# Scatter indices of a mixture-of-experts layer held in two buffers instead of one

### What is the reference?

```python
capacity = max(1, int(CF * N / E))            # 640
topw, topi = jax.lax.top_k(probs, K)          # K = 2
...
disp = jnp.zeros((E, capacity + 1, D), x.dtype).at[se, pos].set(xf[st])   # gather by token
g = jnp.einsum('ecd,edf->ecf', disp, wg)
u = jnp.einsum('ecd,edf->ecf', disp, wu)
eo = jnp.einsum('ecf,efd->ecd', jax.nn.silu(g) * u, wd)
contrib = gathered * (sw * keep.astype(x.dtype))[:, None]
out = jnp.zeros_like(xf).at[st].add(contrib)  # scatter-add by token
x = x + gb * out
```

### What was edited?

The tile `s_idx` becomes two tiles, chosen by the parity of the expert. The scatter of an expert reads the one of its parity. The copy writes the one of its parity, and its wait on `sc_d` is taken out. The order of the instructions on each engine stays, and so does the same wait in front of `yo`.

```diff
-        s_idx = sb("s_idx", [P, CT], I32)
+        s_idx = [sb(f"s_idx{i}", [P, CT], I32) for i in range(2)]
...
-            def scatter(e):
+            def scatter(e, par):
...
                     nc.gpsimd.indirect_dma_start(
-                        out=out_rows, out_offset=bass.IndirectOffsetOnAxis(ap=s_idx[:, a:a + 1], axis=0),
+                        out=out_rows, out_offset=bass.IndirectOffsetOnAxis(ap=s_idx[par][:, a:a + 1], axis=0),
                         in_=yo[:, a, :], in_offset=None, compute_op=ALU.add).then_inc(sc_d, 16)
...
                 gather(e + 1, 1 - par)
-                scatter(e - 1)
+                scatter(e - 1, 1 - par)
...
-            scatter(E - 2)
-            scatter(E - 1)
+            scatter(E - 2, 0)
+            scatter(E - 1, 1)
...
             def find_targets(e, par):
 
-                wait(dve, sc_d, e * CT * 16 + 16)
-                V.tensor_copy(s_idx[:, :], g_idx[par][:, :])
+                V.tensor_copy(s_idx[par][:, :], g_idx[par][:, :])
```

### Where does the old version spend its time?

The page is one execution under the profiler, slowest core; times in us unless marked ns, Lnnn a source line. Parts: engine busy times, 40 slices in busy tenths (PEclk is TensorE's granted clock), DMA queues, the critical chain, the costliest instruction groups (busy, mean ns, idle before and its releaser), DMA issues.

```text
span 744.6 us, 13847 instructions
## 1 busy us (share of the span) xinstructions
PE 586.8 (79%) x4041; PEld 545.8 (73%) x4041; DVE 479.2 (64%) x1306; ACT 319.3 (43%) x717; POOL 295.1 (40%) x440
## 2 busy tenths in 40 slices
PE   3999788998993001699969969969969969969991
PEld 2677677887772001599969959959959959969990
DVE  2688898997777877677537637637636636535531
ACT  4577577875544000255325425324324324434430
POOL 6689757876783700220240240240330330420404
PEclk9999999999996555599989989989989989989996
DMA  4312268535567300252162152252242342430303
GB/s 126 109 64 73 73 200 251 154 111 169 191 190 233 120 1 0 72 156 85 51 141 85 58 134 85 69 121 85 80 111 85 94 96 85 115 76 1 37 0 35
DMA packets 87793, 74.85 MB, mean 101 GB/s; under 512 B 7996, under 2 KB 84166, under 8 KB 87752
## 3 DMA queue, kind: packets, MB, share of 16 engines
q1 hardware_dynamic: 78760, 58.63, 25.7%
q0 software_dynamic: 8992, 15.73, 10.0%
HBM read 52.32 MB, written 22.03 MB: 100 GB/s over the span
## 4 chain that ended last, share of the span: by engine, by line
PE 37%; DVE 22%; issue 12%; POOL 10%; DMA 5%; DVEq 1%; ACT 1%; POOLq 0%; SPq 0%; ACTq 0%
PE bank L1328 21%; PE bank L1340 10%; POOL out L528 6%; DMA out<-yo,s_idx 3%; POOL xg L518 3%; PE bank L1288 2%; DVE feat L844 2%; DVE hit L897 2%; DVE x L863 2%; PE bank L1302 1%; DVE yo L1064 1%; DVE hid L1074 1%; DVE st L865 1%; DVE hid_l L1079 1%; PE bank L1243 1%
## 5 line engine op out<-in xcount | busy, mean ns | idle before, releaser
L1328 PE MATMUL bank<-xT_h,w_h 128*128 128x320 f32 x512 | 164.7, 322 | 42.1 <-DVE hid L1074 40.1
L1328 PE MATMUL bank<-xT_l,w_h 128*128 128x320 f32 x512 | 162.7, 318 | 0.4 <-issue 0.4
L1328 PE MATMUL bank<-xT_h,w_l 128*128 128x320 f32 x512 | 162.4, 317 | 0.0
L518 POOL DMA_INDIRECT xg<-h_rows,g_idx x40 | 42.7, 1068 | 301.6 <-DVE g_idx L1017 291.8
L1328 PEld LDWEIGHTS bank<-xT_h,w_h 128*128 128x128 f32 x512 | 100.2, 196 | 45.8 <-DVE hid L1074 41.8
L672 ACT CAST hid_h<-hid 128x320 fp32r<-128x320 f32 x128 | 58.9, 460 | 136.9 <-DVE hid L1074 132.9
L1074 DVE TENSOR_TENSOR hid<-act_g,bank 128x320 f32<-128x320 f32 x128 | 62.2, 486 | 82.9 <-ACT act_g L668 64.4
L668 ACT ACTIVATE act_g<-bank 128x320 f32<-128x320 f32 x128 | 55.8, 436 | 115.0 <-PE bank L1328 110.2
L1328 PEld LDWEIGHTS bank<-xT_l,w_h 128*128 128x128 f32 x512 | 100.4, 196 | 0.9 <-issue 0.9
L1328 PEld LDWEIGHTS bank<-xT_h,w_l 128*128 128x128 f32 x512 | 100.1, 195 | 0.0
L1340 PE MATMUL bank<-w_h,hid_h 128*128 128x256 f32 x320 | 93.1, 291 | 0.4 <-DVE hid_l L1079 0.4
(11 more groups left out here) (189 smaller groups left out, 1179.4 us busy)
## 6 DMA issues: line engine op xcount, KB each, us to landing
w_raw<-wg SPq DMA_DIRECT2D x32, 256.0 KB, 3.3
w_raw<-wu SPq DMA_DIRECT2D x32, 256.0 KB, 4.4
w_raw<-wd SPq DMA_DIRECT2D x16, 512.0 KB, 6.0
x_in<-x SPq DMA_DIRECT2D x32, 128.0 KB, 2.1
q_store<-qT SPq DMA_DIRECT2D x32, 128.0 KB, 1.8
q_in<-q_store SPq DMA_DIRECT2D x32, 128.0 KB, 2.1
x_re<-x SPq DMA_DIRECT2D x32, 128.0 KB, 2.1
out<-x SPq DMA_DIRECT2D x32, 128.0 KB, 1.9
```

The source lines that it names most:

```text
L518: nc.gpsimd.indirect_dma_start(out=xg[par][:, a, :], out_offset=None, in_=h2_rows, in_offset=bass.IndirectOffsetOnAxis(ap=g_idx[par][:, a: ...
L1328: last = MM(bank[2 * h + m][:, 0:HCAP], W[i][:, f, at:at + P], XT[j][:, k, cols], start=n == 0, stop=n == 3 * KC - 1)
```

### How fast was the old version?

| | before |
|---|---|
| median of 3 executions | 745.66 us (744.47 to 749.24) |
| profiled execution: its time, its span | 746.98 us, 744.6 us |
| PE (TensorE matmul) busy | 586.8 us, 79% of the span |
| DVE (VectorE) busy | 479.2 us, 64% |
| ACT (ScalarE) busy | 319.3 us, 43% |
| POOL (GpSimd) busy | 295.1 us, 40% |
| chain that ended last | PE 37%, DVE 22%, issue 12%, POOL 10%, DMA 5% |
| matmul time, lines 1328 and 1340 (sums of the rows) | 489.8 us and 274.5 us |

### Faster or slower?

New time over old: 0.9303, so faster.

| | before | after |
|---|---|---|
| median | 745.97 us (4 runs, 744.47 to 749.24) | 694.32 us (4 runs, 693.49 to 695.47) |
| profiled execution: span | 744.6 us | 692.3 us |
| mean granted clock of the span | 0.905 | 0.925 |

The time after is 0.9303 of that before, with a 95% interval of 0.9269 to 0.9338: 51.7 us less.

What follows compares the result with a forecast made beforehand. The prediction took TensorE to set the pace in the expert loop. Some 38.5 us of idle time and 12 us of clock, about 50.5 us, with up to 2 us perhaps lost again, gave about 694 us, range 687 to 705 us.

Steps and rivals of the forecast that it cites:

- The main cause: VectorE's wait at the s_idx copy, fourth slice of an expert, six times, 40.3 us; TensorE idles with it, 39.5 us.
- The idle time: TensorE's stops in the expert loop behind VectorE's wait at the copy: some 38.5 of 39.5 us come back.
- small waits: Short TensorE waits in the expert loop that would stay, so only some 38.5 of 39.5 us come back.
- The clock: Slow TensorE matmuls after each pause, at lower granted clock: 2.0 us per expert, 12 us for six, come back.
- No new wait: At the next expert's weighting, about 20 us after the scatters finish near 440 us: no new wait replaces the old.
- Up to 2 us lost again at the transposes of the gathered rows: TensorE reaches the transposes of the gathered rows earlier, which may lose up to 2 us again.
- The sum: Some 38.5 us of idle time and 12 us of clock, about 50.5 us saved, giving about 694 us.
- The strongest way to be slower: TensorE without its pause is granted 0.79 clock throughout: about 59 us per period, some 764 us; slower had chance 0.02.

### Why was the prediction right, and the steps that missed?

**The main cause: a wait in program order.** VectorE waited six times, 40.3 us in all, in front of a copy of 128x5 integers that takes 0.17 us, until the previous expert's five scatter-adds had landed. The hidden products behind it in VectorE's order free TensorE's banks, so TensorE stood still too (39.5 us in ten waits). With both buffers and the wait put back, the kernel took 746.20 us, 1.0001 of the kernel before; without the wait it took 694.32 us. With the wait in place the second buffer gives nothing; it is what makes it lawful to leave the wait out. The other way to be rid of the wait brings most of the gain too: with one buffer and the copy three slices later, where the scatters had landed, the kernel took 697.27 us.

**The idle time, forecast at 38.5 us.** It was 39.7 us, what is left of the 51.7 us when the clock's part is taken off; TensorE's idle time in the two traces fell by 39.7 us. The forecast took TensorE's 39.5 us of waits less one for small waits that would stay. They did not: in the changed kernel no gate or up matmul of the expert loop waits for a hidden product any more. So this term was 1.2 us too small.

**The clock, forecast at 12 us, 2.0 us for each of six experts.** It was 12.0 us: 10.6 on the twelve matmuls behind each pause (3.42 to 3.57 us instead of 1.76), 0.9 on the transposes and 0.5 on one down product. The six were not equal, 1.7 to 2.7 us each. That it is the pause that brings it was shown by filling the pause in four experts with 50 extra matmuls: there the twelve took 1.77 to 2.03 us, in the two that kept an idle pause 3.54 and 3.57 us, in one execution and at the same DMA share, and the kernel became faster, 740.82 against 745.47 us, though it did more. The Trainium skill (TensorE: Matmul & The Clock Gate, section "HAM oscillation — how this bites in real kernels") tells of the same pattern: a wait in each turn of a loop lets the clock drop, and the next tile starts slow, every time. The trace of before agrees, with six pauses and six slow starts.

**The size of the pause.** With one buffer and the copy and its wait moved by half a slice, the kernel took 726.06 us, 31.7 above the changed one. In five of the six experts TensorE's pause shrank to 3.3 to 4.2 us, and the slow matmuls behind it still cost 1.5 to 3.0 us, 1.9 on average, against 2.0 behind the long pauses of before. So the piece of slow clock did not shrink with the pause as the idle time did. In the sixth the pause was 1.2 us, the granted clock stayed at 1.00, and only 0.2 us was lost behind it. The cost of the clock did not go in proportion to the pause.

**No new wait: right.** The prediction said that the next reader of the scatters' semaphore, the weighting of the next expert's output, comes about 20 us after they land. In the changed kernel the last scatter of an expert is issued at 428.9 us, a scatter lands 3.7 us after that, and the weighting starts at 453.7 us, 21 us later.

**Up to 2 us lost again at the transposes of the gathered rows: this step missed.** The 60 transpose matmuls from 370 to 690 us waited for nothing. The expert's period fell from about 55 us to 45.8 us and the gathers still came in time.

**The sum: 694 us was not what the steps add up to.** The time before of 745.7 us less 50.5 us is 695.2 us, and with up to 2 us lost again it is up to 697 us. The forecast named 694 us, 1 to 3 us under its own terms and with no reason given. The measured 694.32 us came from the small waits that went as well (1.2 us) and from the 2 us that were not lost. That the two numbers meet within 0.4 us is luck; the mechanism and the size of its two main terms are not.

**The strongest way to be slower, less clock without the pause, 764 us: it did not come.** The granted clock was 1.00 in every stretch of 50 us from 330 to 680 us. The whole of TensorE's mean clock even rose, from 0.905 to 0.925.

**What stays open.** The kernel with one buffer and the late copy is 3.0 us slower than the changed one. It loses 1.9 us in the first pass through TensorE's loop, in an issue gap of 1.55 us and in matmuls at a granted clock of 0.62 behind it, and 1.9 us in the next three experts, where TensorE waits 2.0 us in all for a hidden product; at 370 us it had been 0.4 us ahead. Why the gap is longer and why these waits are there was not tried, so it is not shown that the second buffer gives none of these 3.0 us.

### What carries over to other kernels?

In an engine that runs in program order, look at every wait in front of a small instruction and ask what stands behind it: the price of the wait is what the next engine loses, here 6.6 us of TensorE's time for a copy of 0.17 us. Either remove the hazard with a second buffer or ask for the wait later, when it is already met: 694 and 697 us here. Where the pause reaches TensorE, count the slow matmuls behind it as well, here 1.5 to 3.0 us for each pause of 3.3 to 7 us, and none for one of 1.2 us.

### What was unexpected of the hardware?

- TensorE's pause was cheaper filled than idle. With 6.0 us of useless matmuls in place of an idle pause of about the same length, the next twelve matmuls took 2.0 us instead of 3.5, and the kernel was 0.6% faster.
- The matmuls behind a pause started 0.27 us apart (442.54, 442.80, 443.07), and 0.15 us apart at full clock (433.76, 433.91, 434.06): a factor of 1.8, close to the step between the levels of 2.4 and 1.2 GHz.
- An indirect scatter-add of 128 rows of 1 KB held GpSimd for 1.56 us and landed 3.7 us after its start, 2.2 us after its end. The five went out 1.9 us apart, so the last one started 7.5 us after the first: of the 11.3 us from the first start to the last landing, the issue of the others took two thirds. The Trainium skill (DMA: Bandwidth & Descriptors, section "Anatomy of one DMA — SWDGE (gpsimd) path") gives about 2.0 us of fixed time plus the bytes at 436 KB per us. For these 131 KB that is an estimate of 2.3 us; the trace agrees for the part behind the issue, 2.2 us.
